# Node weights centred ahead of time, the first norm's scale put on ACT, and hops overlapped by one body

## What was changed

Three things. The node weights and rows (wsC, the bias of the first two additions, the last weights and bias) have their row mean taken off in the set-up, so that u1, u2 and u3 have mean zero over a row, and their norms are a scale alone; `apply` on nodes becomes a copy with a scale, and the negated mean is no longer worked out in `scale`. The multiply of the nodes' first product by the first norm's scale, out of PSUM, moves from DVE (`sum1`) to eight copies on ACT (`scale1`). And all seven hops beside the nodes stand in one block: the last body of a hop is also the first body of the next (a "hand" body with an order of its own), the next hop's gather and load wait for the stored table themselves. All places in PLAN and NODE_ORDER for these hops are other numbers, and the deepest hop is 5 bodies deep. The diff, cut to its core:

```diff
     "nodes": {
-        "apply3": (8, 0.12), "stats1": (2, 0.71), "turn0": (3, 3.11), "load": (0, 3.48), "product0": (4, 3.93),
-        "turn3": (8, 4.07), "sum3": (9, 4.37), "copy3": (8, 5.04), "copy0": (3, 5.39), "root": (1, 5.76),
-        "store": (11, 6.13), "hidden0": (8, 6.41), "relu0": (8, 6.49), "add0": (2, 6.9), "dst_store": (4, 7.18),
-        "relu1": (8, 7.18), "dst_gather": (4, 8.04), "hidden1": (8, 9.85), "scale": (1, 11.78), "apply4": (10, 12.27),
-        "sum2": (6, 13.56), "sum1": (4, 14.52), "second": (8, 19.33),
+        "dst_store": (12, 0.79), "turn0": (3, 1.19), "apply3": (8, 1.84), "copy3": (8, 2.1), "product0": (4, 2.14),
+        "sum3": (9, 2.22), "turn3": (8, 2.22), "load": (1, 4.72), "copy0": (3, 6.75), "relu0": (8, 6.85),
+        "add0": (2, 6.87), "dst_gather": (11, 7.33), "hidden0": (8, 9.11), "scale": (1, 9.87), "sum2": (6, 10.22),
+        "relu1": (8, 12.65), "root": (1, 12.9), "hidden1": (8, 13.3), "store": (12, 13.78), "scale1": (4, 14.59),
+        "sum1": (4, 16.76), "stats1": (2, 18.28), "apply4": (10, 18.64), "second": (8, 19.21),
     },
...
-                    dve.tensor_tensor(wsC[:, :], wsI[:, :], bank[5][:, 0:P], ALU.subtract)
+                    dve.tensor_tensor(wsC[:, :], wsI[:, :], bank[5][:, 0:P], ALU.subtract).then_inc(S("wsC_left"), 1)
+                    dve.wait_ge(S("wsC_left"), 1)
+                    rows_of = (wsC[:, :], row["L1_gnn_b_self"][:, :], row["L3_gnn_b2"][:, :], ws2[:, 0, :], ws2[:, 1, :])
+                    for k, x in enumerate(rows_of):
+                        last = dve.tensor_reduce(node_mean[:, k:k + 1], x, mybir.AxisListType.X, ALU.add)
+                    last.then_inc(S("node_sums"), 1)
+                    dve.wait_ge(S("node_sums"), 1)
+                    dve.tensor_scalar(node_mean[:, 0:5], node_mean[:, 0:5], 1.0 / P, None, ALU.mult
+                                      ).then_inc(S("node_sums"), 1)
+                    dve.wait_ge(S("node_sums"), 2)
+                    to = (wsC[:, :], bsC[:, :], b2C[:, :], ws2[:, 0, :], ws2[:, 1, :])
+                    for k, x in enumerate(rows_of):
+                        dve.tensor_scalar(to[k], x, node_mean[:, k:k + 1], None, ALU.subtract)
...
             def gather(self, pool, u):
                 Q, p = self.Q, u.parity
                 need(pool, Q(self.raw_read), u.done - 2)
-                hold(pool, Q)
+                if first(u.no) and self.after is not None:
+                    self.after.stored(pool)
+                hold(pool, S)
                 for j in range(tiles_in(u)):
...
                 p = self.scaled(act, u, step)
                 for j in range(nt):
                     at = lane * UT + j
-                    last = act.activation(dst[:, j, :], src[:, j, :], ACT.Identity, bias=n_nm[p][:, at:at + 1],
-                                          scale=n_rs[p][:, at:at + 1])
+                    if self.edges:
+                        last = act.activation(dst[:, j, :], src[:, j, :], ACT.Identity, bias=n_nm[p][:, at:at + 1],
+                                              scale=n_rs[p][:, at:at + 1])
+                    else:
+                        last = act.activation(dst[:, j, :], src[:, j, :], ACT.Copy, scale=n_rs[p][:, at:at + 1])
                 last.then_inc(self.Q(done), 1)
...
-                    need(pe, Q("u1_ready"), u.done - 1)
+                    need(pe, Q("u1_ready" if self.edges else "u1_scaled"), u.done - 1)
...
+                def scale1(u):
+                    p = self.scaled(act, u, "scale1")
+                    act.wait_ge(Q("self_done"), u.done)
+                    need(act, Q("u2_ready"), u.done - 1)
+                    for j in range(UT):
+                        last = act.activation(n_u1[:, j, :], psA[:, j * P:(j + 1) * P], ACT.Copy,
+                                              scale=n_rs[p][:, j:j + 1])
+                    last.then_inc(Q("u1_scaled"), 1)
...
+                    if not self.edges:
+                        dve.reciprocal(rs[:, :], n_sd[:, :]).then_inc(Q("scales"), 1)
+                        return
                     dve.reciprocal(rs[:, :], n_sd[:, :]).then_inc(Q("nodes_rs"), 1)
                     dve.wait_ge(Q("nodes_rs"), v.done)
                     dve.scalar_tensor_tensor(paired(nm, 4 * UT), moment(n_st, 1, 4 * UT), -1.0, paired(rs, 4 * UT),
...
-                                      xinh[1][:, 0:nt, :] if self.edges else over(a2_row, nt), ALU.add
+                                      xinh[1][:, 0:nt, :] if self.edges else over(a2C, nt), ALU.add
                                       ).then_inc(Q("u2_ready"), 1)
...
                     rs = n_rs[self.scaled(dve, u, "sum1")]
-                    dve.wait_ge(Q("self_done"), u.done)
-                    need(dve, Q("u2_ready"), u.done - 1)
+                    if self.edges:
+                        dve.wait_ge(Q("self_done"), u.done)
+                        need(dve, Q("u2_ready"), u.done - 1)
                     if self.edges:
                         dve.wait_ge(Q("a1_in"), u.done * 16)
-                    dve.tensor_tensor(n_u1[:, 0:nt, :], tiles(psA, nt), each(rs, 0, nt), ALU.mult
-                                      ).then_inc(Q("u1_scaled"), 1)
+                    if self.edges:
+                        dve.tensor_tensor(n_u1[:, 0:nt, :], tiles(psA, nt), each(rs, 0, nt), ALU.mult
+                                          ).then_inc(Q("u1_scaled"), 1)
                     dve.wait_ge(Q("u1_scaled"), u.done)
                     dve.tensor_tensor(n_u1[:, 0:nt, :], n_u1[:, 0:nt, :],
-                                      xinh[0][:, 0:nt, :] if self.edges else over(row["L1_gnn_b_self"], nt), ALU.add
+                                      xinh[0][:, 0:nt, :] if self.edges else over(bsC, nt), ALU.add
                                       ).then_inc(Q("u1_ready"), 1)
                     dve.wait_ge(Q("u1_ready"), u.done)
                     self.stats(dve, u, 1, n_u1, nt)
...
         def segments(segs, more=False):
-            def streams(seg, which):
-
-
-                hop, nodes, origin = seg["hop"], seg["nodes"], seg["origin"]
+            def stretches():
+
+                start = 0
+                for n, seg in enumerate(segs):
+                    hop, hand = seg["hop"], n + 1 < len(segs)
+                    bodies = seg["bodies"] - hand - (n > 0)
+                    yield seg, start + (n > 0), bodies, [(hop, start, 1, 0)], seg["order"]
+                    start += seg["bodies"] - hand
+                    if hand:
+                        segs[n + 1]["hop"].after = hop
+                        before = start - seg["bodies"] + 1
+                        yield (None, start, 1, [(hop, before, 0.5, 0), (segs[n + 1]["hop"], start, 0.5, 10)],
+                               seg["hand_order"])
+
+            def streams(stretch, which):
+
+
+                _, start, _, hops, order = stretch
                 out = []
-                if hop is not None:
-                    out += [(hop.plan[step][1], (f, 1, hop.plan[step][0], NU))
-                            for step, f in which(hop).items() if step in hop.plan]
+                for hop, at, slope, base in hops:
+                    if hop is not None:
+                        out += [(base + slope * hop.plan[step][1], (f, 1, at + hop.plan[step][0] - start, NU))
+                                for step, f in which(hop).items() if step in hop.plan]
+                nodes = segs[0]["nodes"]
                 if nodes is not None:
-                    order = seg["order"]
+                    origin = segs[0]["origin"] - start
                     for step, f in which(nodes).items():
                         if step not in nodes.plan:
                             continue
@@ -1688,71 +1781,65 @@
                 out = [step for _, step in sorted(out, key=lambda x: x[0])]
                 return out
 
+            plan = list(stretches())
+            last_hop, nodes = segs[-1]["hop"], segs[0]["nodes"]
             with nc.Block() as block:
...
         lengths = [NU + max(at[0] for at in hop.plan.values()) for hop in chain]
-        spare = nodes.bodies - sum(lengths)
-        for k in range(len(lengths)):
-            lengths[k] += max(0, (spare + len(lengths) - 1 - k) // len(lengths))
-        parts = []
-        for k, hop in enumerate(chain):
-            parts.append(segment(hop, nodes=nodes, origin=-sum(lengths[:k]), bodies=lengths[k],
-                                 order=NODE_ORDER[hop.front, hop.post]))
-        segments(parts[0:3], more=True)
-        segments(parts[3:7])
+        lengths[-1] += max(0, nodes.bodies - sum(lengths) + len(lengths) - 1)
+        segments([segment(hop, nodes=nodes, bodies=length, order=NODE_ORDER[hop.front, hop.post],
+                          hand_order=HAND_ORDER[hop.front, hop.post]) for hop, length in zip(chain, lengths)])
         long_lived.close()
```

(105 more changed lines are left out.)

86 lines of the change are left out of this document (46 added, 40 removed), and 62 rows, old and new, of tables (HAND_ORDER, NODE_ORDER).

## The computation

```python
x = layernorm(x + L0(x, src, dst, edge_weight))   # 3 graph convolutions with batch norm, ELU
x = layernorm(x + L1(x, src, dst))                # feat @ w_self.T + b_self + mean of neighbours (feat @ w_neigh.T)
x = layernorm(x + L2(x, src, dst))                # 4 graph convolutions, GELU, then a row norm, gamma, beta
x = layernorm(x + L3(x, src, dst))                # 2 SAGE layers, 256 hidden features, ReLU between
# layernorm(x) = (x - mean) / sqrt(var + 1e-5); x is 100000 x 128 f32, 25000 edges sorted by dst
```

## Where the time went without the edit

| | |
|---|---|
| median of 3 runs | 5126.48 us (5122.57 to 5126.98) |
| profiled execution | 5114.93 us |
| its span | 5113.1 us |
| DVE busy | 3669.7 us (72%) |
| PE busy | 3507.5 us (69%) |
| POOL busy | 3054.7 us (60%) |
| ACT busy | 2657.7 us (52%) |

### Profiler output for the unedited kernel

How to read it: one execution, slowest core, us unless ns; L and a number is a source line. 1 busy time by engine, 2 the same in 40 slices (tenths; PEclk the granted TensorE clock), 3 DMA queues, 4 the chain that set the end, 5 groups by cost and what they waited for, 6 DMA issues and landing times. The chain is left out here.

```text
span 5113.1 us, 65771 instructions
## 1 busy us (share of the span) xinstructions
PE 3507.5 (69%) x18160; PEld 2604.2 (51%) x18160; DVE 3669.7 (72%) x6762; ACT 2657.7 (52%) x5630; POOL 3054.7 (60%) x2734
## 2 busy tenths in 40 slices
PE   0884444434437778787877887666787999958876
PEld 0332443333435556665665665555566566536654
DVE  7885545545579979987776877898888455458884
ACT  0001545545525558876776875444777444425554
POOL 0763757767676636636756766665775444416665
PEclk9997666656568789998888898777888999979988
DMA  3321323433344535543333432222555333235552
GB/s 121 106 92 32 103 91 118 128 100 125 121 147 168 168 118 172 184 138 109 123 119 98 134 125 79 93 93 89 182 192 171 102 106 105 93 109 182 181 170 77
DMA packets 238513, 634.43 MB, mean 124 GB/s; under 512 B 60749, under 2 KB 91306, under 8 KB 237409
## 3 DMA queue, kind: packets, MB, share of 16 engines
q1 hardware_dynamic: 152920, 477.53, 26.3%
q0 software_dynamic: 81536, 152.95, 11.1%
q10 hardware_dynamic: 3856, 1.64, 0.1%
HBM read 374.85 MB, written 258.59 MB: 124 GB/s over the span
## 5 line engine op out<-in xcount | busy, mean ns | idle before, releaser
L905 POOL DMA_INDIRECT raw<-tab_z,slot_idx x588 | 684.6, 1164 | 284.9 <-issue 172.6
L794 DVE BATCH_NORM_STATS2 n_st<-n_u 128x6 f32<-128x256 f32 x1960 | 694.8, 418 | 29.3 <-POOL n_u L1399 8.9
L905 POOL DMA_INDIRECT raw<-tab_g,slot_idx x588 | 586.7, 998 | 197.8 <-issue 171.3
L859 PE MATMUL wide<-w_L_gnn_W,agg 128*128 128x128 f32 x2352 | 439.9, 364 | 263.8 <-DVE agg L1230 256.6
L859 PEld LDWEIGHTS wide<-w_L_gnn_W,agg 128*128 128x128 f32 x2352 | 418.4, 274 | 306.5 <-DVE agg L1230 262.2
L1399 POOL TENSOR_TENSOR n_u<-n_xin,c_row 128x1024 f32<-128x1024 f32 x98 | 230.7, 2354 | 548.0 <-PE wide L853 545.3
L1320 ACT ACTIVATE n_x<-n_u,n_nm,n_rs 128x128 f32<-128x128 f32 x980 | 390.0, 480 | 191.6 <-DVE n_nm L1596 180.8
L1230 DVE TENSOR_TENSOR_SCAN agg<-same,agg,wide 128x1024 f32<-128x1024 f32 (+1 forms) x192 | 440.0, 2292 | 67.6 <-PE wide L1041 50.2
L1493 PEld LDWEIGHTS wide<-ws,n_hT 128*128 128x128 f32 x3136 | 442.8, 229 | 79.1 <-issue 79.1
L1482 PE MATMUL wide<-n_x3T,ws 128*128 128x512 f32 x784 | 410.0, 656 | 89.8 <-ACT n_x3T L1540 86.8
L1493 PE MATMUL wide<-ws,n_hT 128*128 128x128 f32 x3136 | 461.4, 317 | 0.0
(11 more groups left out here) (241 smaller groups left out, 8384.7 us busy)
## 6 DMA issues: line engine op xcount, KB each, us to landing
xinh<-xs_x SPq DMA_DIRECT2D x120, 512.0 KB, 5.0
n_xin<-in_x_dram SPq DMA_DIRECT2D x98, 512.0 KB
out_dram<-n_out SPq DMA_DIRECT2D x98, 512.0 KB
tab_z<-outr SPq DMA_DIRECT2D x72, 512.0 KB
xs_x<-xnew SPq DMA_DIRECT2D x72, 512.0 KB, 3.0
tab_a<-outr SPq DMA_DIRECT2D x72, 512.0 KB, 2.7
tab_g<-outr SPq DMA_DIRECT2D x72, 512.0 KB, 2.7
xinh<-tab_a SPq DMA_DIRECT2D x48, 512.0 KB, 3.9
```

The source lines that it names most:

```text
L794: return dve.bn_stats(st[:, pair, :], src[:, j:j + 2, :].rearrange("p t f -> p f t"))
L859: last = pe.matmul(dst[:, j * P:(j + 1) * P], lhs[:, j, :], rhs, start=True, stop=True)
L905: pool.indirect_dma_start(out=raw[p][:, j, :], out_offset=None, in_=self.table, in_offset=bass.IndirectOffsetOnAxis(ap=column(self.idx, u. ...
```

## Expected

No engine is full throughout: DVE bounds a part, chains between in-order engines most, PE the last hop. About 85 of 212 us off DVE plus about 10 net from joins give 95 us, hence 5030 us, range 4925 to 5125.

## Timing with the edit

Run time went down by 2.2%.

The changed kernel took 5007.69 us in the median (5004.10 to 5016.79, 4 runs) beside 5124.52 us for the kernel before (5121.03 to 5126.98): a ratio of 0.9775, 95% interval 0.9758 to 0.9792, or 117 us less. The profiled execution has a span of 5008.7 us (before 5113.1).

The account below looks back on a forecast made before the run.

Parts of the forecast that it names:

- The forecast gain: Whole kernel: about 85 us from work taken off DVE plus about 10 us net from the joins, 95 us.
- 212 us off DVE: Hops beside nodes: multiply out of PSUM (98 times 1.210 us) and norms' shift leave DVE; about 85 us counted as gained.
- the forecast's 1.0 us a body: The 212 us taken off DVE, spread over some 206 bodies of hops and node units.
- The last part, where TensorE was to hide all: Last hop: PE takes 243 us with DVE at 126, so DVE's lighter work gains nothing there.
- 98 times 0.947 us: Nodes' norms on DVE: the shift of the norms leaves DVE, about 98 times 0.947 us, part of the 212 us.
- ACT's load: Hops beside nodes: copies add 285 us, applications give 144 back; net 141 us more, 0.7 a body, with room kept.
- The bias's saving: Nodes' norms on ACT: 1568 applications without bias fall from 480 to 388 ns, 144 us back.
- The joins: Between hops: overlap and one barrier less may bring 10 to 20 us, about 10 net; bodies 206 before, 207 after.
- The other side: New order: ACT's eight copies lengthen the path, 0.7 us waits a body, some 150 us, 5180 us; slower: 0.12.

## Review

### Why the prediction was right, and where its sum was not

The prediction said 5030 us, range 4925 to 5125, faster; 5007.69 us was measured. Direction and range hold. The forecast gain was 95 us, the measured one 117, but it is made up of other parts.

**The main cause** is the nodes' norms that need a scale alone, 54 of the 117 us, with the new order of the steps close behind at 46. Walking from the changed kernel back to the kernel before, one part at a time, in ratios to the kernel before: 0.9775 as changed; 0.9805 with the first product's multiply back on DVE; 0.9911 with the negated mean and the bias back too; 1 with the old order as well. So these norms make 1.06% (54 us), the new order of the steps 0.89% (46 us), the multiply's move 0.30% (15 us), together 115 of the 117 us. The norms are worth 51 us when they are put back first, and 44 us in the old order; the sizes hold within some 10 us. What is called the order here is all that the last step of the walk changes: places and depths, the spare bodies gathered at the end, one block in place of two, the shared bodies (nothing by themselves, see below), and TensorE's next first product, which waits for the multiply only and no longer for the addition; the centring in the set-up is in it too, as a cost.

**The arithmetic: near in size, less so in place.** The prediction took 212 us off DVE and counted about 85 us of it as gained: close to all where DVE is full, a third where chains of waits rule, nothing in the last hop. The two parts of the arithmetic gave 70 us, and DVE's busy time fell by 169 us. That only a part of DVE's time counts holds. Where it counts was forecast less well. Hop by hop, against the kernel with the old arithmetic in the new order (one execution of each; hops that an edit left alone differ by up to 7 us between two such executions), the arithmetic took off 3.2, 12.7, 19.3, 7.9, 17.0 and -0.5 us in the first six hops and 14.6 us from the last hop to the end. The second hop is the one in which DVE was busy 242 of 250 us in a slice, though only 409 of 464 us in the whole hop before: by the forecast's 1.0 us a body its 29 bodies had 29 us less to do on DVE, and they gained 12.7. The last part, where TensorE was to hide all, gained too.

DVE's operation that works out the negated mean for the norms' shift was read wrongly. It was put at 98 times 0.947 us, 93 us. That mean was no cost of the operation: in the kernel before it took 0.20 us in 67 of 100 cases, and 2.42 us on average in the 33 in which a GpSimd addition ran at the same time. In the new order, put back alone, it takes 319 ns, 32 us in all, and costs the kernel 0.78% or 40 us, while ACT's wait for the norms' scales rises from 34 to 56 us; the bias on ACT, put back alone, costs 34 us; both together 51. So DVE's load, from which the prediction worked out the gain, is not the whole reason: ACT's relief weighs about as much.

**ACT's load: oversized.** It was forecast to rise by 141 us and rose by 57. The eight copies of a unit overlap, 212 us where 285 were counted (784 at 364 ns). The bias's saving was forecast at 144 us and measured as 144 (625.0 against 480.6 us for the nodes' applications with and without it).

**The joins: missed.** Ten to 20 us were expected from the overlap of hops and the barrier less. With the hops put end to end again the kernel took 5005.2 us against 5007.7: nothing. The prediction itself had said that the nodes' units set the number of bodies, 207 with and without the overlap. The one block in place of two was not tried by itself.

**The order: left out of the sum.** The prediction named the new places only as a danger. They give 46 us without any change of the arithmetic. The kernel before shows one source: in the hop with the row norm of the second layer, DVE's small operation stood right behind the step whose end lets GpSimd go on to two additions in a row, and took 3.28 us a time on average, 49 us in the hop, with ACT waiting 109 us behind it. Moving that one step ahead, and nothing else, made the old kernel 0.49% (25 us) faster and the operation 0.20 us long. In the new order with the old arithmetic the operation takes 195 ns in that hop. The other 20 us or so of what is called the order here were not taken apart.

**The other side.** The prediction's way to a slower kernel was that ACT's eight copies would lengthen the path in the new order, for 150 us of new waits. There it did not come: in the changed kernel DVE's addition waits 115 us for the copies, and the move of the multiply is still a gain. In the old order it did: with the new arithmetic in the old order, the copies right ahead of the addition that needs them, the kernel took 5253.3 us, 127 us more than before by its ratio. DVE waited 410 us for ACT's copies, which stood in ACT's list behind other work, 10.70 us in one body for 2.12 us of copying. So the same move is a gain of 15 us in one order and a loss of 171 us in the other. The two orders differ in all other places too; no run moved the copies alone to an earlier place, so that their place is the reason rests on this wait and is not shown by itself.

So the forecast gain of 95 us was 85 for the arithmetic, 15 too many, and 10 for joins that gave none, with the 46 us of the order left out. That 5030 us came within 23 us of the measured time is in part luck, since these errors partly cancel.

### What to carry to other kernels

Before a small operation's mean is used as a price, look at its single instances: a mean far above the least can be a collision or a wait, and here it went away, and in part moved to another instruction, with the order alone. Work moved to another engine is priced by where it lands in that engine's list: ask what stands ahead of it and who waits behind it. Filling the joins of stages brought nothing here, where another stream sets the number of rounds.

### What the runs showed of the hardware

DVE and GpSimd hold one another up on certain pairs of instructions. Timeline of the changed kernel in its affine hop, POOL and DVE:

```profile
3133.12 2.36 POOL L984 TENSOR_TENSOR outr<-sq,r_L_gnn_beta 128x1024 f32<-128x1024 f32 x1
3134.57 1.43 DVE L850 BATCH_NORM_STATS2 np_st<-sq 128x6 f32<-128x256 f32 x4
...
3135.43 2.35 POOL L1462 TENSOR_TENSOR n_u<-n_xin,c_row 128x1024 f32<-128x1024 f32 x1
...
3135.91 2.96 DVE L1693 TENSOR_TENSOR n_u<-n_u,n_rs 128x1024 f32<-128x1024 f32 x1
```

The multiply with two inputs in SBUF, 1.21 us alone (82 cases), starts inside POOL's addition and takes 2.96 us, about as if it began at POOL's end (3137.78); the statistics, with one input, ran at their usual pace beside POOL's other addition. The Trainium skill, "SBUF — State Buffer", section "Who interferes with whom", states that a DVE instruction with two SBUF inputs contends with a GpSimd instruction that reads SBUF, and that one with at most one such input, outside the modes that use both of DVE's ports, does not. By that rule, the trace agrees: 5.24 us for the small operation across two additions, 0.20 us without. So the changed kernel still pays some of it: the multiply's mean is 1466 ns in the stretch.

It goes the other way too. Between 4440 and 4720 us of the same kernel the multiply began about 0.25 us ahead of GpSimd's addition 13 times; it kept its 1.22 us, and the addition took 3.16 to 3.20 us in place of 2.36:

```profile
4653.59 1.22 DVE L1693 TENSOR_TENSOR n_u<-n_u,n_rs 128x1024 f32<-128x1024 f32 x1
...
4653.85 3.16 POOL L1459 TENSOR_TENSOR n_u<-outr,n_xin 128x1024 f32<-128x1024 f32 x1 [4.08 <-DVE outr L1733]
```

The recorded starts alone do not tell which of the two is held: the small operation of 5.24 us is recorded 0.55 us ahead of GpSimd's first addition (3253.69 and 3254.24) and was held all the same.

Eight short ACTIVATEs on 128 columns in a row, with a scale alone, take 2.12 to 2.48 us here, where eight times the single duration of 388 ns would be 3.1 us. With a bias too, eight take 3.18 us, where eight times 480 ns would be 3.84.
